# Fewer clock-keeping matmuls at the start and some in later gaps, reordered opening work, first row maxima on VectorE

**Profile.** One profiled execution on the slowest core, in us unless ns is written; L12 is line 12 of the kernel. 1 busy time (PEld: TensorE's weight loads), 2 busy tenths in 40 slices (PEclk: granted clock), 3 DMA queues, 4 the chain that ended last, 5 costly groups with the idle time before them and its releaser, 6 DMA issues.

```text
span 216.6 us, 4181 instructions; the slowest of 8 cores (214.4 to 216.6 us)
## 1 busy us (share of the span) xinstructions
PE 195.3 (90%) x1663; PEld 140.7 (65%) x1663; DVE 114.5 (53%) x252; ACT 115.1 (53%) x275; POOL 53.6 (25%) x51
## 2 busy tenths in 40 slices
PE   8868699978999999999996799996699999989995
PEld 8853555956764544544445689974377777668994
DVE  4268533698857565750114336138897987024422
ACT  2127558616665545646434356542367686880762
POOL 5159436122009997000000140016000000001200
PEclk9999769999999999999999999999999999999999
DMA  6999180000000089994991000059800000000000
GB/s 120 248 317 343 48 257 10 5 0 2 3 0 0 0 185 208 222 199 125 321 327 49 2 0 3 0 174 303 303 0 3 0 3 0 5 3 0 3 0 11
DMA packets 3601, 20.57 MB, mean 95 GB/s; under 512 B 545, under 2 KB 1045, under 8 KB 2431
## 3 DMA queue, kind: packets, MB, share of 16 engines
q1 hardware_dynamic: 3583, 20.32, 33.7%
HBM read 15.65 MB, written 0.06 MB: 73 GB/s over the span
## 4 chain that ended last, share of the span: by engine, by line
PE 72%; DVE 12%; POOL 5%; DMA 4%; ACT 3%; issue 2%; SPq 1%; DVEq 0%; ACTq 0%
PE ps L986 10%; PE ps L647 8%; PE ps L979 7%; PE ps L1252 7%; PE ps L1243 6%; PE ps L1173 6%; PE ps L1187 5%; DVE xa_MX L771 5%; PE ps L980 4%; DMA arena<-in_ctx 4%; PE ps L505 3%; PE ps L225 2%; PE ps L917 2%; PE ps L494 2%; PE ps L117 2%
## 5 line engine op out<-in xcount | busy, mean ns | idle before, releaser
L748 ACT ACTIVATE arena<-ps 125x448 f32<-125x448 f32 x96 | 49.8, 542 | 32.2 <-PE ps L980 22.2
L781 DVE TENSOR_REDUCE xa_MP<-ps 112x1 f32<-112x500 f32 x72 | 45.6, 674 | 15.1 <-PE ps L647 14.5
L183 POOL TENSOR_TENSOR ln_rstd<-ln_var,minus_half 112x1 f32<-112x1 f32 x9 | 5.7, 633 | 108.2 <-DVE ln_var L167 108.2
L1279 ACT ACTIVATE arena<-ps,consts 128x112 f32<-128x112 f32 x64 | 17.2, 359 | 11.8 <-PE ps L1252 11.8
L986 PE MATMUL ps<-arena,ytw 125*64 125x448 f32 x96 | 22.2, 559 | 0.0
L979 PE MATMUL ps<-Q,YH 128*125 128x448 f32 x48 | 20.6, 430 | 0.2 <-ACT arena L748 0.2
L1173 PE MATMUL ps<-Q,KS 128*125 128x224 f32 x96 | 20.0, 298 | 0.3 <-ACT arena L748 0.2
L979 PEld LDWEIGHTS ps<-Q,YH 128*125 128x125 f32 x48 | 8.9, 184 | 15.7 <-ACT arena L748 13.7
L117 PE MATMUL ps<-minus_half 128*128 128x128 f32 x116 | 17.8, 312 | 0.9 <-POOL euler L1507 0.9
L1173 PEld LDWEIGHTS ps<-Q,KS 128*125 128x125 f32 x96 | 15.0, 186 | 4.7 <-ACT arena L748 3.0
L117 PEld LDWEIGHTS ps<-minus_half 128*128 128x128 f32 x116 | 16.9, 228 | 1.5 <-POOL euler L1507 0.9
(11 more groups left out here) (168 smaller groups left out, 294.0 us busy)
## 6 DMA issues: line engine op xcount, KB each, us to landing
W<-in_w SPq DMA_DIRECT2D x4, 2048.0 KB
KS<-W SPq DMA_DIRECT2D x12, 375.0 KB, 6.7
V<-in_fold SPq DMA_DIRECT2D x1, 1280.0 KB, 15.9
arena<-in_a SPq DMA_DIRECT2D x2, 512.0 KB, 11.7
arena<-in_a SPq DMA_DIRECT2D x1, 1024.0 KB, 6.0
arena<-in_a SPq DMA_DIRECT2D x3, 256.0 KB, 8.8
arena<-in_ctxT SPq DMA_DIRECT2D x1, 750.0 KB, 12.2
arena<-in_ctx SPq DMA_DIRECT2D x1, 672.0 KB
```

The costliest lines, as they stand in the source:

```text
L748: nc.scalar.activation(K.PT[:, st % 2, i, :], K.ps[0:TT, self.SCORE_BANKS[n % 2], 0:UC], ACT.Exp, scale=self.scale).then_inc(self.exp_done, 1)
L781: nc.vector.tensor_reduce(K.xa_MP[0:BR, i:i + 1], K.ps[0:BR, self.MAX_BANKS[n % len(self.MAX_BANKS)], 0:KC], axis=AX.X, op=ALU.max).then_i ...
```

**Timings so far.**

| what | value |
|---|---|
| time, 3 runs | 218.88, 220.62, 220.65 us (median 220.62) |
| the profiled execution's own time | 218.68 us |
| its span, slowest core (range of the 8 cores) | 216.6 us (214.4 to 216.6) |
| TensorE matmul busy | 195.3 us, 90% of the span |
| VectorE busy | 114.5 us, 53% |
| ScalarE busy | 115.1 us, 53% |
| GpSimd busy | 53.6 us, 25% |
| mean granted TensorE clock by core | 0.976 to 0.992 |
| chain that ended last, by engine | PE 72%, DVE 12%, POOL 5%, DMA 4%, ACT 3% |

**Reference program.**

```python
x = x + L0_xattn(layernorm(x), ctx)   # inside: causal self attention (16 heads of 32) + FFN, then
                                      # cross attention to ctx (16 heads, keys normalised) + FFN
x = x + L0_ffn(layernorm(x))          # 8 experts of 512 hidden units, top 2
x = x + L1_xattn(layernorm(x), ctx)   # cross attention, 16 heads of 8
x = x + L1_ffn(layernorm(x))          # 8 experts, top 1
```

```python
q, k, v = project(xn), project(yn), project(yn)
a = softmax(q @ k.T * D ** -0.5)      # self attention multiplies a by a mask afterwards
o = a @ v
```

**Patch.** The start has 18 clock-keeping matmuls instead of 26, and six further groups stand in the self attention. The output projection of the self attention comes ahead of a background job. POOL fills `YLM` while the first layer norm's result is on its way to it, and clears `QM` after the mask. VectorE copies the keys of the self attention before it sums the context, and scales the first batch of the context later. The rows of the first maxima are written by VectorE in one operation instead of ScalarE in four, and TensorE's products for the next unit's maxima follow the first score instead of going ahead of it.

```diff
 class SelfAttention, pe_values:
             last.then_inc(self.tr_done, 1)
+        self.K.keep_clock(7, 3)
         pe.wait_ge(self.v_copied, 2)
 class CrossAttention, pe:
-            if st == 0:
-                for n in range(self.layer.MAX_FIRST):
-                    self.pe_max(pe, n)
...
             for i in range(STEP_T):
                 self.pe_scores(pe, st, i)
+                if (st, i) == (0, 0):
+                    for n in range(self.layer.MAX_FIRST):
+                        self.pe_max(pe, n)
                 for n in self.maxima(w, k, i):
                     self.pe_max(pe, n)
 gpsimd:
             ln_xy.pool(pool)
+            pool.wait_ge(ln_xy.xa_ready, ln_xy.xa0 + 1)
+            nc.gpsimd.memset(K.YLM[0:64, :].bitcast(F32), 1.0).then_inc(ylm_filled, 1)
             sa.pool(pool, sa_cleared)
             bg.pool_centre(pool)
+            sa.pool_mask(pool)
             nc.gpsimd.memset(K.QM[0:64, :].bitcast(F32), 0.0).then_inc(qm_cleared, 1)
-            nc.gpsimd.memset(K.YLM[0:64, :].bitcast(F32), 1.0).then_inc(ylm_filled, 1)
-            sa.pool_mask(pool)
 tensor:
-            K.keep_clock(0, 26)
+            K.keep_clock(0, 18)
             pe.wait_ge(consts_loaded, 16)
             ln_xy.pe(pe)
+            K.keep_clock(1, 2)
             sa.pe_projections(pe)
+            K.keep_clock(1, 4)
             sa.pe_scores(pe)
             bg.pe(pe, 3)
+            K.keep_clock(7, 6)
             sa.pe_values(pe)
+            K.keep_clock(7, 2)
+            sa_out.pe(pe)
             bg.pe(pe, 1)
-            sa_out.pe(pe)
 scalar, for xa0 and xa1:
-            xa0.act_max_rows(act, 0)
 vector:
+            sa.dve_keys(dve, sa_cleared)
             bg.dve_mean(dve, o)
-            sa.dve_keys(dve, sa_cleared)
...
-            ln3a.dve(dve, o, lambda: bg.dve_scale(dve, 0))
+            ln3a.dve(dve, o)
             ff1_out.dve_base(o)
+            bg.dve_scale(dve, 0)
...
             for b in range(NBLK):
                 xa0.dve_first_max(dve, b)
+            xa0.dve_max_rows(dve)
             xl0.dve_queries(dve, 2)
...
                 xa1.dve_first_max(dve, b)
+            xa1.dve_max_rows(dve)
             xa1_out.dve_base(o)
```

More of the change, by code:

```diff
@@ L1668, in _ @@
             bg.act(act, 2)
-            xa1.act_max_rows(act, 0)
             xa1.act(act)
```

**Estimate beforehand.** Before the cross attentions a chain over all engines was taken to bind the kernel. 220.6 - 3 (opening) + 2 (cross attention starts) = 219.6, with a little ScalarE time returned 219.4 us; range 216.9 to 221.4.

**After the run.** The edit cost 0.57% of the run time.

| | before | after |
|---|---|---|
| time, median of 20 runs each | 220.09 us | 221.3 us |
| ratio of after to before | | 1.0057 (95% interval 1.0033 to 1.008) |
| profiled execution, spans of the 8 cores | 214.4 to 216.6 us | 215.9 to 219.2 us |
| mean granted TensorE clock by core | 0.976 to 0.992 | 0.977 to 1.000 |

The change made the kernel 0.6% slower, where 0.5% faster was forecast. Two of the 20 runs of the kernel after took about 244 us, with one die at a lower clock; they are left out of the ratio.

The account below looks back on a forecast made before the run.

Parts of the forecast that it names:

- VectorE's reductions start about 1.1 us later: Start of both cross attentions: VectorE writes rows, then first score, then maxima; costs +0.9 us and +1.1 us.
- the opening gives 3 us: Before the cross attentions: fewer clock-keeping matmuls, moved key copies, earlier output projection and a kept-up clock together save 3 us.
- 1 for the output projection ahead of the key job and the clock kept up: Opening: output projection before a 2 us key job at half clock, and the clock kept up, give perhaps 1 us.
- the 2 us that did not come: Opening: with 18 clock-keeping matmuls projections start near 8.5 instead of 10.6 us, and later steps follow some 2 us sooner.
- +2 from the starts: Starts of the two cross attentions: the later maxima add 2 us to the kernel's time.
- The forecast's other way: First weights or context land no earlier than needed today; opening gives only 1 us, later maxima cost full 2 us: 221.6 us.

**Why the prediction was wrong.**

**The main cause of the outcome.** The cross attentions start later than they could, and that eats more than the opening gains. With the order of scores and maxima and the writing of the first rows both put back, and the rest of the change left in, the kernel took 217.32 us, ratio 0.9889 to the kernel before; with the whole change 221.3 us, ratio 1.0057. Two changes for the worse lie in those starts: the order of work, shown at full clock, and a lower TensorE clock that follows from the new waits. The order, with VectorE's writing of the rows, costs 2.1 us, the clock about 0.9 us more, and the opening gives back 1.6 us.

**The forecast that VectorE's reductions start about 1.1 us later and that this costs 0.9 us in the first cross attention and 1.1 us in the second: this step held.** From the first product for the row maxima to the first value product the first cross attention took 17.5 us before and 18.5 us after on the cores at full clock; in the second the stretch from the last row-maximum product went from 8.7 to 9.8 us. The products for the next unit's maxima need no rows, and before they filled the time in which the rows were written. Behind the first score the reductions began 1.1 us later in the second cross attention (1.92 us after the transposition of the maxima instead of 0.78), and VectorE, back to back with its reductions, set the pace of all scores that follow. In the first cross attention there is a second way to the same loss: VectorE writes the rows ahead of the last query subtractions, which the maxima need. With the maxima put ahead of the score again but VectorE still writing the rows, that start stayed at 18.5 us, and the kernel took 220.23 us. With ScalarE writing the rows again but the first score still ahead, it took 18.3 us on seven cores, and the kernel 221.07 us. Only with both put back did the starts return to 17.5 and 8.7 us.

**What the prediction left out: the clock.** It counted idle time of TensorE in the new starts but not what that does to the matmuls behind it. In the profiled run three cores (1, 3, 6) needed 19.9 to 20.1 us for the first start, where the others needed 18.5 to 18.6, and six needed 10.3 to 11.1 us for the second, where two needed 9.8. The window from 155 to 160 us of one of these cores shows a granted clock of 0.53, a mix of the two levels 1.2 and 2.4 GHz, and pairs of score matmuls take 0.60 us at the low level against 0.37. Clock-keeping matmuls placed in these waits brought the clock to 1.00 on all cores in the windows at 53 to 58 and 155 to 165 us, and the time from 221.3 to 220.03 us with the order unchanged. The two starts together then took a mean of 28.5 us instead of 29.7. The Trainium skill, page "TensorE: Matmul & The Clock Gate", section "What's actually happening", says that the gate gives only these two levels, the low one after idleness and the high one after sustained work. That agrees with the trace here, where the fall comes behind the waits of the row maxima: from 48 to 53 us TensorE was busy for 4.0 to 4.4 us before the change and for 3.3 to 3.7 after it. Why only three cores of eight fell there stays open. The kernel before is not free of it: in its second start two cores took 10.2 us, against 8.6 or 8.7 on four.

**The forecast that the opening gives 3 us: this term was mis-sized, it gave 1.6 us.** The first row-maximum product came at a mean of 42.7 us over the cores before and of 41.1 us after. Of the 3 us forecast, 2 were for the shorter clock-keeping at the start, with VectorE's key copies moved so as not to hold it up, and 1 for the output projection ahead of the key job and the clock kept up. It is the 2 us that did not come. With 26 clock-keeping matmuls again, and only the opening changed, the first row-maximum product came at 41.7 us: the other edits of the opening, the key copies among them, gave 1.0 us together, and the shorter start 0.8 us on top (40.9 us). Two errors went into the 2 us.

First, the gain was read from one core. On that core (4) the projections began at 10.62 us in the kernel before, the latest of the eight; the mean was 9.75 us. After the change it was 8.88 us, not 8.5, since on five cores TensorE waited 0.53 to 1.23 us for the weights. So the projections began 0.9 us sooner, not 2. The clock was read from the same core: it was at 0.50 between 26 and 31 us there, which held the key job and the output projection at half speed, while core 0 had 1.00 in the same stretch. Core 4's first row-maximum product went from 44.1 to 40.4 us, more than forecast, core 0's only from 41.9 to 41.0 us. Three cores of the kernel before had the lowest clock in the opening (3 and 7 with 0.57 from 13 to 20 us, 4 with the 0.50) and came to that product at 43.4 to 44.1 us; the other five, at 0.76 or 1.00, came at 41.7 to 42.6 us.

Second, what was gained upstream was taken to carry through. The self attention's scores did begin 2.6 us sooner in the mean (15.06 to 12.42 us), with VectorE's key copies ahead of its context sum. But VectorE's next wait in program order is for a sum that needs the rows of biases, and their load lands between 17 and 19.5 us: VectorE waited for it on all eight cores, 0.56 to 2.01 us, and the sum began only 0.9 us sooner (19.10 to 18.22 us). With that sum taken behind the normalisation instead, and only the opening changed, the first row-maximum product came 0.6 us sooner; what holds the rest was not found. These are differences of means of single profiled runs, and five kernels with the same opening lie between 40.5 and 41.3 us, so 0.6 and 0.8 us are little clear of that spread; the times of these two kernels (217.42 us with the sum later, 217.9 us with 26 matmuls) are not clear of that of the opening alone (217.32 us). What each of the other edits of the opening brings, the output projection ahead of the key job above all, was not taken apart.

**The sum.** Forecast: -3 from the opening, +2 from the starts. In the profiles: -1.6 from the opening and +3.0 from the starts, of which 2.1 is the order at full clock and about 0.9 the clock: it costs the changed kernel 1.4 us in the mean of the starts, and it had cost the kernel before 0.5. The mean span rose by 1.4 us. The forecast's other way, a gain of 1 us in the opening against the full 2 us of the starts for 221.6 us, came near the measured 221.3 us. A late load did bind, as it said, but the opening gave more than that and the starts cost more.

**What to carry to other kernels.**

Before a wait on a value is reached, let run what doesn't need it: the products for the next maxima filled the time in which the rows were written, and a first score 1.3 us sooner after the transposition was worth nothing while VectorE set the pace. Read a stage on all cores before taking its durations: one core can carry a low clock that others don't have. And when a chain is started earlier, look in each engine's program order for the next instruction that waits on a load, since the gain can end there.

**What was unexpected of the hardware.**

- Cores that run the same program part ways in the clock: in one run of the kernel after the first start of the cross attention took 18.5 to 18.6 us on five cores and 19.9 to 20.1 us on three, with nothing between.
- Four or five small matmuls on constants, 1.16 us in the second start, of which 0.87 us had been a wait anyway, sufficed to hold 1.00 from 53 to 58 us and from 155 to 165 us on all eight cores. The first score on core 2 then came 1.11 us after the transposition (154.50 less 153.39), as on core 5 without them (154.61 less 153.48 is 1.13): they cost no time.
- The row operation on 4 partitions by 448 elements took VectorE 0.61 us, where ScalarE's four operations took 1.06 us. The faster operation did not make the kernel faster.
